# First attention: the turn of the negated maxima moves from behind the fourth score of a group to behind the eighth

### What does this kernel compute?

```python
def _L0_xattn_ref(q, k, v):            # q = layernorm(x), k = v = ctx, (b, 128, 512) each
    h = 8
    qh = q.reshape(b * h, d // h, m)   # d = 128, m = 512
    kh = k.reshape(b * h, d // h, -1)
    vh = v.reshape(b * h, c // h, -1)
    qk = jnp.einsum('bdm,bdn->bmn', qh, kh) * scale
    sm = jax.nn.softmax(qk, axis=-1)
    return jnp.einsum('bmn,bcn->bcm', sm, vh).reshape(b, c, m)
x = x + _L0_xattn_ref(_layernorm(x), ctx_2048, ctx_2048)
```

### Which lines change?

The position of the turn within a group, `TURN`, becomes 8 in place of 4. The three expressions that had its value written into them are rewritten in `TURN`: the choice of banks in the last group, that in the group before it, and the list of five banks which those two share. The rows of the very first groups, which are made another way in step -1, stay behind the fourth score.

```diff
-    SCORES, TURN = G * NT, 4
+    SCORES, TURN = G * NT, 8
 ...
     def ring(s, use):
         if s.k == GROUPS - 1:
-            return wide[(SCORES + 1 - 5 + (use if use < TURN else use - 1)) % 5]
+            return wide[(SCORES - TURN + (use if use < TURN else use - 1)) % 5]
         if s.k == GROUPS - 2 and use > TURN:
-            return wide[(use - 5) % 5]
+            return wide[(use - TURN - 1) % 5]
         return ring_ps[(s.k * (SCORES + 1) + use) % 3]
 
 
-    wide = [...] + [ring_ps[((GROUPS - 2) * (SCORES + 1) + use) % 3] for use in range(2, 5)]
+    wide = [...] + [ring_ps[((GROUPS - 2) * (SCORES + 1) + use) % 3] for use in range(TURN - 2, TURN + 1)]
 ...
-                if s.k == -1 and k == TURN - 1:
+                if s.k == -1 and k == NT - 1:
                     pe.wait_ge(max_parts_done, 2)
                     pe.wait_ge(ident_ready, 2)
```

More of the change, by code:

```diff
@@ L375, in ring @@
         if s.k == GROUPS - 1:
-            return wide[(SCORES + 1 - 5 + (use if use < TURN else use - 1)) % 5]
+            return wide[(SCORES - TURN + (use if use < TURN else use - 1)) % 5]
         if s.k == GROUPS - 2 and use > TURN:
-            return wide[(use - 5) % 5]
+            return wide[(use - TURN - 1) % 5]
         return ring_ps[(s.k * (SCORES + 1) + use) % 3]
-    wide = [max_ps[1][:, 0], max_ps[1][:, 1]] + [ring_ps[((GROUPS - 2) * (SCORES + 1) + use) % 3] for use in range(2, 5)]
+    wide = [max_ps[1][:, 0], max_ps[1][:, 1]] + [ring_ps[((GROUPS - 2) * (SCORES + 1) + use) % 3] for use in range(TURN - 2, TURN + 1)]
     def use_of(k):
```

### What did one profiled run look like?

How to read it: one execution, slowest core, us unless ns; L and a number is a source line. 1 busy time by engine, 2 the same in 40 slices (tenths; PEclk the granted TensorE clock), 3 DMA queues, 4 the chain that set the end, 5 groups by cost and what they waited for, 6 DMA issues and landing times. The chain is left out here.

```text
span 533.4 us, 9753 instructions; the slowest of 8 cores (528.1 to 533.4 us)
## 1 busy us (share of the span) xinstructions
PE 482.3 (90%) x3382; PEld 234.2 (44%) x3382; DVE 392.6 (74%) x667; ACT 330.8 (62%) x819; POOL 251.6 (47%) x306
## 2 busy tenths in 40 slices
PE   2898999999999999988898799999989989898994
PEld 0232222222222222347787555555554836556461
DVE  5789989888998888217787767788775557667584
ACT  4537676788677887976877547888861225243222
POOL 2977617099910575676862323735514012121352
PEclk9988999999999999998999899999999999999998
DMA  8599192829767442534002003666600000000022
GB/s 183 74 224 213 39 192 62 158 73 257 131 75 103 62 139 89 162 102 126 1 5 57 2 2 77 166 164 166 160 1 1 1 1 2 1 1 1 1 80 79
DMA packets 40697, 45.79 MB, mean 86 GB/s; under 512 B 7194, under 2 KB 27082, under 8 KB 40650
## 3 DMA queue, kind: packets, MB, share of 16 engines
q1 hardware_dynamic: 39598, 44.02, 37.4%
q10 hardware_dynamic: 1052, 1.16, 0.7%
HBM read 27.57 MB, written 6.42 MB: 64 GB/s over the span
## 5 line engine op out<-in xcount | busy, mean ns | idle before, releaser
L620 DVE TENSOR_REDUCE a_neg_max<-banks 128x2 f32<-128x1024 f32 x128 | 151.0, 1217 | 24.6 <-PE banks L797 23.8
L849 ACT ACTIVATE a_P<-banks 128x512 f32<-128x512 f32 x256 | 135.7, 611 | 47.1 <-PE banks L762 45.8
L762 PE MATMUL banks<-a_Q,a_K 98*128 98x512 bf16 x256 | 79.9, 385 | 1.6 <-ACT a_P L849 0.6
L797 PE MATMUL banks<-a_K,a_Q 96*128 96x512 bf16 x256 | 77.7, 389 | 2.2 <-DVE a_neg_max L620 2.1
L736 PE MATMUL banks<-a_P,a_V 128*32 128x512 f32 x512 | 68.2, 611 | 0.0
L762 PEld LDWEIGHTS banks<-a_Q,a_K 98*128 98x128 bf16 x256 | 20.9, 96 | 82.8 <-ACT a_P L849 50.8
L1802 ACT ACTIVATE c_P<-banks,c_bias 128x128 f32<-128x128 f32 x128 | 45.5, 372 | 2.5 <-DVE c_bias L1639 2.5
L580 POOL TENSOR_SCALAR x_res<-x_res 128x1024 f32<-128x1024 f32 x8 | 29.0, 3626 | 13.2 <-ACT x_res L879 12.8
L797 PEld LDWEIGHTS banks<-a_K,a_Q 96*128 96x128 bf16 x256 | 22.9, 99 | 28.1 <-issue 4.6
L1634 DVE TENSOR_REDUCE banks<-banks 128x4 f32<-128x512 f32 x32 | 22.2, 694 | 10.2 <-PE banks L1712 10.0
L1802 ACT ACTIVATION_READ_ACCUMULATOR c_P<-banks,c_bias 128x1 f32 x128 | 27.2, 212 | 0.0
(11 more groups left out here) (296 smaller groups left out, 1081.6 us busy)
## 6 DMA issues: line engine op xcount, KB each, us to landing
a_Q<-a_q_split SPq DMA_DIRECT2D x42, 128.0 KB, 5.6
a_K<-a_k_split SPq DMA_DIRECT2D x42, 128.0 KB, 6.5
w_first_in<-in_x_dram SPq DMA_DIRECT2D x14, 256.0 KB, 5.0
heads_out<-a_out_sb SPq DMA_DIRECT2D x13, 256.0 KB, 2.2
w_third_in<-in_ctxT_dram SPq DMA_DIRECT2D x8, 256.0 KB, 7.2
x_res<-in_w_upT_dram SPq DMA_DIRECT2D x4, 512.0 KB, 11.3
x_res<-in_w_downT_dram SPq DMA_DIRECT2D x4, 512.0 KB, 7.3
c_KD<-in_ctxT_dram SPq DMA_DIRECT2D x32, 64.0 KB, 2.1
```

The costliest lines, as they stand in the source:

```text
L620: dve.tensor_reduce(neg_max[:, p, 2 * u:2 * u + 2], max_ps[u % 2][:, :, :], AX.X, ALU.max, negate=True).then_inc(max_taken, 1)
L762: pe.matmul(ring(s, use_of(k))[:, :], K[i][:, h, n:n + 128], Q[i][:, h, :], start=True, stop=True).then_inc(scores_filled, 1)
L797: last = pe.matmul(max_ps[u % 2][:, j, :], Q[i][0:KROW, h, m:m + 128], K[i][0:KROW, h, :], start=True, stop=True)
L849: act.activation(P[p][j][:, part, :], ring(s, use_of(k))[:, :], ACT.Exp, scale=SCALE).then_inc(exp_done, 1)
```

### How long did it take before?

| | before |
|---|---|
| time, median of 3 runs | 536.26 us (535.8 to 536.78) |
| span of the profiled execution, slowest core | 533.4 us (the cores: 528.1 to 533.4 us) |
| PE busy | 482.3 us, 90% |
| DVE busy | 392.6 us, 74% |
| ACT busy | 330.8 us, 62% |
| POOL (GpSimd) busy | 251.6 us, 47% |
| PE in 120 to 160 us of the span | 38.69 of 40 us busy, granted clock 1.00 |

### What was expected?

TensorE was taken to bound the first attention. Longer steps cost about 1.9 us, vanished waits for the maxima's parts gain 1.4, so about 0.5 us longer: 536.8 us, between 533.6 and 539.6.

### Faster or slower?

Change in run time: +1.0%.

| | before | after |
|---|---|---|
| time, median of 4 runs | 536.03 us (535.43 to 536.78) | 541.76 us (539.55 to 542.88) |
| ratio | | 1.0104, 95% interval 1.0076 to 1.0131 |
| span of the profiled execution, slowest core | 533.4 us | 537.1 us (its own time 539.55 us) |
| spans of the cores | 528.1 to 533.4 us | 533.6 to 537.1 us |

The kernel became 5.7 us slower, about 1%. The granted clocks of the cores are alike (0.982 to 0.994 before, 0.982 to 0.995 after), and at the same clock, 0.988, core 5 took 530.1 us before and core 0 took 534.8 us after, so the difference is not one of clock.

What follows compares the result with a forecast made beforehand.

Steps and rivals of the forecast that it cites:

- The rows' DMA starts about 3 us later: DMA of the turned maxima: half a step, over 5 us, remains before the next step reads; no wait outside transfer-filled stretches.
- The quarter that loses the turn gains 0.34 us, the one that gets it loses 0.56: First and second quarters of most steps: value product 0.34 us earlier, then 0.56 later; eight or nine steps cost about 1.9 us.
- The vanished waits for the parts: Turn's waits for the parts of the maxima in steps 2, 4 and 8 vanish: 1.4 us counted as gained.
- Sum of the two: Whole kernel: 1.9 us lost less 1.4 gained, about 0.5 us longer, 536.8 us.
- The strongest way to the other side: Second quarter: relieved ScalarE has exponentials early, turn hardly waits, each step loses only 0.2 us there; 533.5 us; faster 0.27.

### Why was the prediction wrong?

The prediction was 536.8 us, between 533.6 and 539.6, with no change as the likeliest verdict. The kernel took 541.76 us, against 536.03 before.

The main cause of the measured outcome is the DMA that carries the turned maxima into Q. In steps 2 to 13 of the slowest core it is issued 6.9 to 7.2 us into a step in place of 3.8 to 5.1, and in steps where SyncE has just issued copies of 128 KB or weights of 512 KB its packets start not 1.3 but 2.3 to 4.8 us after the issue; then the next step's first score waits. With that wait taken away alone (the maxima not subtracted) the changed kernel took 533.42 us, 8.3 us less. With the DMA alone issued late in the kernel of before, the turn untouched, it took 544.07 us. With nothing left out and only SyncE's copies of the split keys and loads of weights put behind the maxima's DMA it took 536.93 us.

- **The rows' DMA starts about 3 us later, but over 5 us remains, so no wait outside stretches full of transfers: this is the step that failed.** (The rows are the two rows of Q that take the turned maxima.) The 5 us was right (step 10: issued at 168.98, the last value product before the next step ends at 174.3). What was wrong is that stretches full of transfers are not an exception: every even step from 2 to 10 issues 1.5 MB of copies of the split queries and keys (twelve of 128 KB), from 2.5 us to 10 us into steps 8 and 10 and from 4.5 or 4.9 us to over 12 us into steps 2, 4 and 6, where three loads of 256 KB go before them. The trace of before had late landings: in steps 6 and 7 the maxima's last packet came 5.93 and 5.65 us after their issue, and only 2.6 and 2.4 us were left to the next score. But the largest losses came in steps 8 and 10, where the landing had been quick: issued behind eight copies in place of three, the last packet came 5.4 and 5.2 us after the issue in place of 2.4 and 2.6. The sum left the wait at zero, and it was 8.3 us.
- **The quarter that loses the turn gains 0.34 us, the one that gets it loses 0.56, 0.22 us a step.** In the trace of step 6 it was 0.24 gained and 0.50 lost. With nobody waiting for the maxima, the whole step grew by 0.12 us in steps 5, 6, 11 and 12 and by about 0.27 in steps 3, 7 and 13: 1.3 us in place of 1.9. The mechanism was right: the turn waits for the second exponential of its quarter wherever it stands.
- **The vanished waits for the parts bring 1.4 us, counted for steps 2, 4 and 8.** Without the DMA's wait these steps gained 0.72, 0.99 and 0.20 us in the mean of the cores, and steps 1 and 9, which were not counted, 0.62 and 0.2: 2.7 us. About 0.8 us of it is not the wait itself: in the kernel before three cores lost 1.6 us each in step 1 and one core in step 4, at the lower clock, as told below.
- **Sum of the two: 0.5 us longer.** With nobody waiting for the maxima the pair of kernels stands at 533.42 against 535.67 us. The turn's place is a gain of 2.3 us (1.7 us in the mean of the cores); the sign of this term missed too, by the under-counted steps.
- **The strongest way to the other side, 533.5 us by ScalarE's earlier exponentials.** The turn still waits for an exponential in the second quarter (12 times, 2.2 us in all, in the kernel without the wait), so this did not happen; that 533.4 us was reached without the DMA's wait, near the 533.5 named here, is a coincidence and has the other reason just given.

The metric adds to the loss: it is the slowest core's time, and the wait differs between cores of one execution (2.9 to 7.2 us of TensorE's time). Over all executions the span of the mean core was 535.3 us in the changed kernel and 529.2 us without the wait, 6.1 us apart; that of the slowest core was 539.1 and 530.8 us, 8.3 us apart.

The Trainium skill, in "DMA: Bandwidth & Descriptors", section "Issuing engines are not separate DMA queues", says that DMAs started by different engines run on the same 16 DMA engines and interleave, whoever started them. By that, issuing the maxima from ScalarE does not take them past SyncE's transfers, and the traces agree so far: 4.6 us to their first packet in step 10, behind SyncE's copies, against 1.3 us in the quiet step 9. The same page of the Trainium skill, section "Queues, rings and completion order", has each DMA engine take turns between the queues that have work, a packet at a time. That alone would let 8 KB slip in after few packets; here no packet of it moved from 168.9 to 173.5 us, while 589 packets of the other queue did. The measurement decides; by the landings, the maxima came in the order of issue (in step 10 the keys' copy issued before them landed at 175.58 us, they at 175.65, the copy issued behind them at 176.85). Where exactly the small transfer waits, in the making of its descriptors or in the engines, no run here separates.

### What carries over to other kernels?

When a small transfer that somebody waits for is issued later, its slack is not the time to the reader less a quiet landing time: look up its landing in each step, above all in those where bulk transfers were issued just before it. Its old landing time does not carry over either: count what will have been issued ahead of it at its new place (eight copies in place of three doubled it, from 2.6 to 5.2 us). Such a transfer is best issued ahead of the bulk, and where it can't be, the bulk can be held back behind it if the bulk has slack: here that gave back about 4.8 of 5.7 us. To take traffic out of one stretch can bring the next transfers forward into the same collision: with one in place of six copies of the queries and keys, two weight loads of 512 KB moved up to the small DMA, and the time stayed at 540.22 us.

### What did the runs show that was not expected?

A wait of TensorE can cost more than its length. In the changed kernel with one in place of six copies of the split queries and keys, core 4 waits from 123.5 to 126.5 us for the maxima, and its clock then stands at the lower of its two levels, 1.2 GHz (0.50 of full speed), to about 132 us. The columns are the stretch and its length, busy time and instructions of PE, PEld, DVE, ACT and POOL, the granted clock, the DMA share and GB/s:

```profile
124.00:126.00 2.00, 0.00 (x0) 0.00 (x0) 0.73 (x2) 0.00 (x0) 1.84 (x3) 0.93 0.47 164
126.00:128.00 2.00, 1.54 (x4) 0.58 (x5) 0.00 (x0) 0.83 (x2) 2.00 (x1) 0.50 0.00 0
...
130.00:132.00 2.00, 2.00 (x10) 0.31 (x10) 1.23 (x1) 0.00 (x0) 1.92 (x3) 0.50 0.89 228
132.00:134.00 2.00, 1.93 (x8) 0.65 (x7) 0.74 (x1) 1.50 (x4) 1.83 (x3) 0.86 0.73 245
```

Step 7 of that core, the one behind this wait, took 14.62 us, where cores 0, 2 and 5 took 12.17. The waits of the changed kernel at 149 and 175 us were shorter, and its clock stayed at 1.00 behind both. In the kernel before the same happened behind the waits of step 1: on core 2 the clock fell to 0.61 and 0.54 between 50 and 54 us, and its step took 14.36 us, against 12.80 on core 0, which waited as long for the parts (0.61 us against 0.59) and whose clock did not fall. What decides between the two is left open. But it went with the turn's place: in step 1, 8 of 16 cores took 14.3 to 14.4 us in the kernel before and in its copy that does not subtract the maxima, and none of 40 took over 13.1 us in the changed kernel and its four variants. Part of what the later turn gains in step 1 is thus a lower clock avoided; why it is avoided is not shown.
